# Graph network in four stages: first activations by tile, x behind the adjacency's transfers, weighing after the first message pass, and a new last tail

### What is the reference?

```python
h = relu(layernorm(x));  x = x + (adj.T @ h) / adj.sum(0)[:, None]
h = relu(layernorm(x));  x = x + relu((D1 @ (adj + I) @ D1 @ h) @ w1)     # D1 = diag((deg + 1e-8) ** -0.5)
h = relu(layernorm(x));  x = x + relu(D2 @ (adj + I) @ D2 @ (h @ W.T + b))
h = relu(layernorm(x))
u = h
for _ in range(3):
    v = mlp_uv(adj @ u)      # three layers, leaky relu of slope 0.01
    u = mlp_vu(adj @ v)
x = x + v                    # so five products with adj count
```

### What was edited?

- x: rows 0 to 127 are a transfer of their own, and their normalisation goes ahead of that of rows 128 to 511; the other seven blocks of x are issued by SyncE between the ring's pieces instead of by ScalarE.
- Convolutions: GpSimd, in place of VectorE, adds the sums to x (`add_conv`), in order with its additions of the identity to the ring's pieces. The later steps of the tail move by one slot.
- conv2 no longer turns the normalised rows nor weighs them. The normalised rows are the operand of the first message pass, and that pass's tail multiplies its sums by the first weight, one product of 512 columns for each half, ahead of its two other layers.
- End: the last four pieces are summed for half 0 first and then for half 1; the tail of half 0 begins while half 1 is summed, and half 1 goes on in two quarters of 256 columns with three stores.

```diff
--- before.py
+++ after.py
...
+X_BEHIND = (1, 4, 7, 9, 12, 15, 18)
...
-            for p, kind, end in ((1, "conv1", "message_end"), (2, "conv2", "conv1_end"), (3, "uv", "conv2_end"),
-                                 (4, "vu", "uv_end"), (5, "uv", "vu_end"), (6, "vu", "uv_end"), (7, "last", "vu_end")):
+            for p, kind, end in ((1, "conv1", "message_end"), (2, "conv2", "conv1_end"), (3, "uv_first", "conv2_end"),
+                                 (4, "vu", "uv_first_end"), (5, "uv", "vu_end"), (6, "vu", "uv_end"), (7, "last", "vu_end")):
                 base = p * SC
                 superchunk(base, p, 0, tails[end](base - 1, SC - 1))
                 rest(base, p, kind)
-            run(None, tails["last"](8 * SC - 1, SC - 1))
             last_tail()
...
-            load_x(eng, 0)
+            load_x(eng, 0, 0, 1)
+            load_x(eng, 0, 1)
...
+                    if s == 0 and k in X_BEHIND:
+                        load_x(eng, 1 + X_BEHIND.index(k))
...
-            load_x(eng, 1)
-            load_x(eng, 2)
-
...
-                if j + 3 < HALVES:
-                    load_x(eng, j + 3)
                 eng.wait_ge(normed[j % 2], o + j // 2 + 1)
-                eng.activation(h0[:, j * TH:(j + 1) * TH, 0:P], rows[:, j % 2, :, :], ACT.Relu).then_inc(h0_ready, 1)
+                q = 1 if j == 0 else 0
+                eng.activation(h0[:, j * TH + q:(j + 1) * TH, 0:P], rows[:, j % 2, q:, :], ACT.Relu).then_inc(h0_ready, 1)
+
+            def first_tile():
+
+                eng.wait_ge(tile_normed, 1)
+                eng.activation(h0[:, 0, 0:P], rows[:, 0, 0, :], ACT.Relu).then_inc(tile_ready, 1)
+
+            first_tile()
...
+            def mlp_first(*more):
+                return lambda G, s: slots([(3, 3, copy_acc), (6, 7, biased(0, 0, weighed=False)), (10, 13, biased(1, 0)),
+                                           (16, 19, biased(2, 0)), *more], G, s)
+
+            def conv(d_inv, direct, *more):
+                return lambda G, s: slots([(3, 4, copy_acc), (6, 14, relu_scaled(d_inv)), (16, 24, norm_rows(direct)),
+                                           *more], G, s)
 
             def conv_end(d_inv, *more):
-                return lambda G, s: slots([(3, 4, copy_acc), (6, 12, relu_scaled(d_inv)), (14, 19, norm_rows(True)),
-                                           (17, 22, copy_norm), *more], G, s)
+                return lambda G, s: slots([(3, 4, copy_acc), (6, 12, relu_scaled(d_inv)), (15, 20, norm_rows(True)),
+                                           *more], G, s)
...
-                "conv1": conv(d_inv1, (23, 30, scale_hw(False))),
-                "conv1_end": conv_end(d_inv1, (20, 25, scale_hw(True)), (21, 26, scaled_hi)),
-                "conv2": conv(d_inv2, (21, 29, store_next(hw_done, conv_turn, conv_next_ready, 1))),
-                "conv2_end": conv_end(d_inv2, (20, 25, tail_hi(hw_done, conv_turn))),
+                "conv1": conv(d_inv1, True, (20, 28, copy_norm), (24, 30, scale_hw(False))),
+                "conv1_end": conv_end(d_inv1, (18, 22, copy_norm), (21, 25, scale_hw(True)), (22, 26, scaled_hi)),
+                "conv2": conv(d_inv2, False),
+                "conv2_end": conv_end(d_inv2, (18, 22, normed_end_hi)),
+                "uv_first": mlp_first((22, 25, mlp_store)), "uv_first_end": mlp_first((22, 25, mlp_hi)),
...
+                def active(i, a, b):
+                    eng.activation(end_rows(a, b), end_acc(a, b) if i == 0 else end_tail(a, b), ACT.Prelu,
+                                   bias=mb[:, i:i + 1], alpha=SLOPE).then_inc(end_active, 1)
+
+                eng.wait_ge(end_half_summed, 1)
+                active(0, *FIRST_HALF)
+                eng.wait_ge(end_lin, 1)
+                active(1, *FIRST_HALF)
+                eng.wait_ge(pieces_used, (END + 1) * PER)
+                active(0, *THIRD)
+                active(0, *FOURTH)
+                eng.wait_ge(end_lin, 2)
+                active(2, *FIRST_HALF)
+                eng.wait_ge(end_lin, 3)
+                active(1, *THIRD)
+                eng.wait_ge(end_lin, 4)
+                active(1, *FOURTH)
+                eng.wait_ge(end_lin, 6)
+                active(2, *THIRD)
+                eng.wait_ge(end_lin, 7)
+                active(2, *FOURTH)
+                eng.wait_ge(end_out, 3)
+                store_end(eng, *FOURTH).then_inc(quarter_stored, 16)
...
+            def first_tiles():
+
+                eng.wait_ge(tile_landed, 16)
+                eng.bn_stats(stats[:, 0, 0, :], xs[:, 0, :]).then_inc(tile_stats, 1)
+                eng.wait_ge(tile_stats, 1)
+                eng.bn_aggr(mean_var[:, 0, 0, :], stats[:, 0, 0, :]).then_inc(tile_stats, 1)
+                eng.wait_ge(tile_stats, 2)
+                eng.tensor_scalar(var_eps[:, 0, 0:1], mean_var[:, 0, 0:1, 1], LN_EPS, None, ALU.add).then_inc(tile_var, 1)
+                eng.wait_ge(tile_rstd, 1)
+                eng.tensor_scalar(rows[:, 0, 0, :], xs[:, 0, :], mean_var[:, 0, 0, 0:1], rstd[:, 0, 0:1],
+                                  ALU.subtract, ALU.mult).then_inc(tile_normed, 1)
+                eng.wait_ge(x_landed[0], 16)
+                for q in range(1, TH):
+                    op = eng.bn_stats(stats[:, 0, q, :], xs[:, q, :])
...
+                eng.wait_ge(rstd_ready[0], 1)
+                for q in range(1, TH):
+                    op = eng.tensor_scalar(rows[:, 0, q, :], xs[:, q, :], mean_var[:, 0, q, 0:1], rstd[:, 0, q:q + 1],
+                                           ALU.subtract, ALU.mult)
+                op.then_inc(normed[0], 1)
+
+            first_tiles()
...
-            def add_conv(h, G, s):
-
-                eng.wait_ge(relu_ready[h], G - SC + 1)
-                xt = xs[:, bass.ds(tile0(G, s, h), TH), :]
-                eng.tensor_tensor(xt, cols[:, h, :, :], xt, ALU.add).then_inc(x_updated[h], 1)
...
             def conv(*more):
-                return lambda G, s: slots([(7, 15, add_conv), (8, 16, stats_after), (9, 17, aggr_after),
-                                           (12, 20, shift_after), *more], G, s)
+                return lambda G, s: slots([(9, 17, stats_after), (10, 18, aggr_after), (13, 21, shift_after),
+                                           *more], G, s)
 
             def conv_end(*more):
-                return lambda G, s: slots([(7, 13, add_conv), (8, 14, stats_after), (9, 15, aggr_after),
-                                           (12, 17, shift_after), *more], G, s)
+                return lambda G, s: slots([(9, 15, stats_after), (10, 16, aggr_after), (13, 18, shift_after),
+                                           *more], G, s)
...
+                def add(a, b):
+                    xt = end_xs(a, b)
+                    eng.tensor_tensor(xt, end_tail(a, b).rearrange("p (q f) -> p q f", f=P), xt, ALU.add)\
+                       .then_inc(end_out, 1)
+
+                eng.wait_ge(end_lin, 5)
+                add(*FIRST_HALF)
+                eng.wait_ge(end_lin, 8)
+                add(*THIRD)
+                eng.wait_ge(end_lin, 9)
+                add(*FOURTH)
...
+            def add_conv(h, G):
+
+                eng.wait_ge(relu_ready[h], G - SC + 1)
+                xt = xs[:, tile0(G, G % SC, h):tile0(G, G % SC, h) + TH, :]
+                eng.tensor_tensor(xt, cols[:, h, :, :], xt, ALU.add).then_inc(x_updated[h], 1)
+
...
+                    if G >= SC:
+                        add_conv(0, G)
                     inv_root(0, norm_turn(G), rstd[:, 0, :])
                     for k in diagonal(s)[first:second]:
                         add_identity(p, k)
+                    if G >= SC:
+                        add_conv(1, G)
                     inv_root(1, norm_turn(G), rstd[:, 1, :])
...
             for h in range(2):
+                add_conv(h, 3 * SC - 1)
                 inv_root(h, norm_turn(3 * SC - 1), rstd[:, h, :])
...
+            def end_layer(i, a, b):
+                eng.matmul(end_tail(a, b), mw[:, i, :], end_rows(a, b), start=True, stop=True).then_inc(end_lin, 1)
+
+            def end_turn(a, b):
+                for q in range(a, b, P):
+                    op = eng.transpose(end_tail(q, q + P), end_rows(q, q + P), ident[:, :])
...
+            def end_tails():
+                eng.wait_ge(end_active, 2)
+                end_layer(2, *FIRST_HALF)
+                eng.wait_ge(end_active, 3)
+                end_layer(1, *THIRD)
+                eng.wait_ge(end_active, 4)
+                end_layer(1, *FOURTH)
+                eng.wait_ge(end_active, 5)
+                end_turn(*FIRST_HALF)
+                eng.wait_ge(end_active, 6)
+                end_layer(2, *THIRD)
+                eng.wait_ge(end_active, 7)
+                end_layer(2, *FOURTH)
+                eng.wait_ge(end_active, 8)
+                end_turn(*THIRD)
+                eng.wait_ge(end_active, 9)
+                end_turn(*FOURTH)
+
...
+                def end_pieces():
+
+
+                    for h in range(2):
```

(169 more changed lines are left out.)

26 lines of the change are left out of this document (13 added, 13 removed).

### What does the profiler show before the change?

How to read it: one execution, slowest core, us unless ns; L and a number is a source line. 1 busy time by engine, 2 the same in 40 slices (tenths; PEclk the granted TensorE clock), 3 DMA queues, 4 the chain that set the end, 5 groups by cost and what they waited for, 6 DMA issues and landing times.

```text
span 1574.1 us, 22461 instructions
## 1 busy us (share of the span) xinstructions
PE 1559.8 (99%) x7744; PEld 1316.1 (84%) x7744; DVE 1373.5 (87%) x1712; ACT 1265.9 (80%) x1713; POOL 145.6 (9%) x122
## 2 busy tenths in 40 slices
PE   7999999999999999999999999999999999999998
PEld 7999987888888888888888888888888888888886
DVE  5988899899988999888888889888898888888886
ACT  6877798789887888878888778787787787887875
POOL 2200143130421321000000000000000000000000
PEclk9999999999999999999999999999999999999999
DMA  9999999999999999999999999999999999999994
GB/s 364 325 354 322 320 348 377 354 348 334 329 318 327 331 332 345 339 324 329 327 330 333 323 326 325 332 334 333 318 330 328 327 335 321 328 329 324 355 349 137
DMA packets 149587, 518.00 MB, mean 329 GB/s; under 512 B 16208, under 2 KB 24400, under 8 KB 149472
## 3 DMA queue, kind: packets, MB, share of 16 engines
q1 hardware_dynamic: 141072, 512.03, 91.8%
q10 hardware_dynamic: 7920, 3.93, 0.9%
q0 software_dynamic: 480, 0.59, 0.2%
HBM read 514.40 MB, written 2.10 MB: 328 GB/s over the span
## 4 chain that ended last, share of the span: by engine, by line
PE 95%; DMA 2%; DVE 1%; ACT 1%; issue 0%; POOL 0%; SPq 0%; DVEq 0%; ACTq 0%; POOLq 0%
PE ps L977 26%; PE ps L964 25%; PE ps L967 25%; PE ps L933 6%; DMA xs<-in_x 2%; PE ps L1066 2%; PE ps L945 2%; PE ps L940 2%; PE ps L942 2%; PE ps L1049 1%; PE ps L1048 1%; PE ps L1047 1%; PE ps L1031 0%; PE ps L1024 0%; PE ps L1010 0%
## 5 line engine op out<-in xcount | busy, mean ns | idle before, releaser
L678 DVE TENSOR_TENSOR lo<-ring,hi 128x1024 fp32r<-128x1024 f32 x840 | 1003.5, 1229 | 135.6 <-ACT hi L423 109.5
L423 ACT ACTIVATE hi<-ring 128x1024 fp32r<-128x1024 f32 x840 | 827.8, 1055 | 28.6 <-POOL ring L890 14.9
L964 PE MATMUL ps<-hi,h_lo 128*128 128x512 f32 x1792 | 560.2, 394 | 0.0
L977 PE MATMUL ps<-lo,h_hi 128*128 128x512 f32 x1792 | 553.5, 390 | 0.2
L967 PE MATMUL ps<-hi,h_hi 128*128 128x512 f32 x1792 | 552.5, 390 | 0.0
L977 PEld LDWEIGHTS ps<-lo,h_hi 128*128 128x128 f32 x1792 | 335.1, 188 | 73.5 <-DVE lo L678 3.9
L967 PEld LDWEIGHTS ps<-hi,h_hi 128*128 128x128 f32 x1792 | 336.3, 188 | 70.9
L964 PEld LDWEIGHTS ps<-hi,h_lo 128*128 128x128 f32 x1792 | 330.0, 188 | 63.7 <-issue 0.3
L514 ACT ACTIVATE rows<-ps,mb 128x512 f32<-128x512 f32 x120 | 82.6, 689 | 131.7 <-PE ps L977 74.6
L933 PEld LDWEIGHTS ps<-kept,ring 128*128 128x128 f32 x1152 | 147.8, 194 | 18.4 <-issue 9.1
L933 PE MATMUL ps<-kept,ring 128*128 128x129 f32 x1152 | 149.0, 277 | 9.2 <-ACT kept L368 9.2
(11 more groups left out here) (104 smaller groups left out, 823.6 us busy)
## 6 DMA issues: line engine op xcount, KB each, us to landing
ring<-in_adj_t SPq DMA_DIRECT2D x840, 512.0 KB, 5.3
ring<-in_adj SPq DMA_DIRECT2D x128, 512.0 KB, 5.5
kept<-in_adj_t SPq DMA_DIRECT2D x8, 512.0 KB, 6.8
out<-xs ACTq DMA_DIRECT2D x8, 256.0 KB, 6.0
xs<-in_x ACTq DMA_DIRECT2D x7, 256.0 KB, 12.2
xs<-in_x SPq DMA_DIRECT2D x1, 256.0 KB, 3.8
mw<-in_L_gnn_uv_W POOLq DMA_DIRECT2D x3, 64.0 KB, 5.8
h_next<-in_L_gnn_vu_W POOLq DMA_DIRECT2D x2, 64.0 KB, 5.9
```

The lines of the kernel that those rows point to most:

```text
L423: eng.activation(hi[:, k % HI, :], piece_source(k, s, G), ACT.Copy).then_inc(hi_ready, 1)
L678: eng.tensor_tensor(lo[:, k % LO, :], piece_source(k, s, G), hi[:, k % HI, :].bitcast(F32), ALU.subtract).then_inc(lo_ready, 1)
L964: eng.matmul(acc(s % 2, h), b[:, k, :], hi[:, k % HI, h * BANK:(h + 1) * BANK], start=first, stop=False)
L977: op = eng.matmul(acc(s % 2, h), a[:, k, :], lo[:, k % LO, h * BANK:(h + 1) * BANK], start=False, stop=last)
```

### What were the times without the change?

| | |
|---|---|
| median of 3 runs | 1575.82 us (1575.55 to 1576.18) |
| profiled execution | 1575.87 us, span 1574.1 us |
| TensorE busy | 1559.8 us (99%), granted clock 1.00 |
| VectorE busy | 1373.5 us (87%) |
| ScalarE busy | 1265.9 us (80%) |
| GpSimd busy | 145.6 us (9%) |
| moved | 518 MB, 329 GB/s |
| chain that ended last | TensorE 95%, DMA 2%, VectorE 1%, ScalarE 1% |

### What was predicted before the run?

TensorE, busy 99% of the span, was taken as the bound, so only its idle time or lost work counts. Terms -2.4 (start) - 2.8 (conv2) - 1.8 (end) + 1.0 (GpSimd) = -6.0 us gave 1569.8 us, between 1566.0 and 1573.0.

### Did it help?

Change in run time: +0.23%.

The changed kernel takes 1579.72 us in the median of 12 runs (1578.94 to 1580.18), the kernel before 1576.12 us beside it: a ratio of 1.0023, 95% interval 1.0015 to 1.003. It is 3.6 us slower. The profiled execution took 1579.63 us, its span is 1577.8 us.

A forecast was written before the change was run, and what follows sets the result against it.

The forecast's parts named there:

- the term for the convolutions: Convolution tails: GpSimd's larger additions, queued behind identity additions, make VectorE's statistics late at times; charged 1 us in all.
- The slack: Convolution tails: VectorE has some pieces in hand, so GpSimd's lateness was charged only 1 us in all.
- The other side: Convolutions: each of 16 GpSimd additions loses TensorE 0.7 us, adding 11 us, about 1580 us; slower overall got 0.04.
- GpSimd's addition: Convolution tails: 128x128 additions took 8.76 us for four where pieces were landing; the new ones are four times as large.
- conv2's lost transposes: conv2: a half's four transposes hold TensorE for 0.35 us; dropping them in eight halves saves 2.8 us.
- the product with the first weight only moves: conv2 to the next pass: the product moves at nearly the same price, so it gives nothing.
- The start: Kernel start: one-tile steps and a smaller transfer landing about half a microsecond sooner let TensorE begin about 2.4 us earlier.
- are not short of data: Kernel start: the pieces following the first have their data in time, so the 2.4 us is kept.
- The end: Last tail and store: 4.4 us plus 2.6 us, less 0.9 us for the layer among the last products; 1.8 us saved.

### Why was the prediction wrong?

The kernel took 1579.72 us, 3.6 more than before, where 6.0 less were forecast. The main cause: the convolutions' tails were moved one slot later (a slot is the place in a superchunk's order of pieces at which a step of the tail is put) behind GpSimd's addition, and this, with the addition itself, made TensorE wait. With the additions back on VectorE and the old slots, and all else as changed, the kernel took 1571.32 us: 8.4 us less than the changed kernel and 4.8 less than the one before. Of the 8.4 us, 5.1 to 5.9 are the slots (1577.20 us with VectorE adding at late slots) and 2.5 to 3.3 the engine (1574.59 us with GpSimd adding at old slots). Half of the 8.4 us lay in one chain of steps: with only the second weight of half 1, the copy ahead of it and the bias behind it put back by one slot in conv1, the kernel took 1575.66 us, 4.1 us less.

- **The step that failed** is the term for the convolutions, +1 us for GpSimd's lateness. The waits cost 11.4 us: 6.45 in conv1, where TensorE's work did not change, and 4.95 in conv2. The moved slots had no price at all. The prediction asked when the sums are in x, and not what stands behind each moved step. In conv1, half 1, TensorE's second weight went from slot 27 to 28 and VectorE's bias from 28 to 29, but ScalarE's scaling stayed at 30. In the first of these tails ScalarE had already waited 3.57 us there without harm, since it was that far ahead of TensorE; at 4.53 us TensorE's next weight load waited 0.73 us for ScalarE's rounded piece and then 0.51 us for VectorE's remainder of it.
- **The slack** was looked for in VectorE, said to have some pieces in hand, and was not there. In the two convolution passes the weight loads waited 11.8 us for VectorE's remainders and 6.1 us for ScalarE's rounding, against 3.9 and nothing before; ScalarE in turn waited 22.5 us for GpSimd's additions of the identity (14.9 before).
- **The other side**, about 1580 us if each of the 16 additions on GpSimd cost TensorE 0.7 us, met the measured time by luck. Its reason holds for a third of the 8.4 us: the additions cost 2.5 to 3.3 us, 0.2 us each.
- **GpSimd's addition** was feared because its additions of the identity took 8.76 us for four. That row was not slow work or pieces still landing: 5.05 us of it are the first of the four, whose piece had landed 0.07 us before it began and which ended only when VectorE had formed four remainders back to back. Alone such an addition took 0.45 us; the additions to x, four times as large, took 1.28 to 2.32 us each.
- **conv2's lost transposes** were put at 2.8 us, 0.35 us a group of four, read from the group's start to the next matmul's. The price was higher: where nothing waits, a piece with such a group behind it and the piece after it take 1.72 + 1.47 us instead of 2 x 1.36, so the group costs 0.47 us, and eight cost 3.8 us. That the product with the first weight only moves was right: it cost 0.91 us a half before and 0.89 in the next pass. Together 4.0 us are saved where nothing waits (11.1 in conv2, less 7.1 in the next pass).
- **The start**: the first tile landed 1.9 us sooner (half a microsecond was forecast) and TensorE began 3.5 us earlier, held then by the first piece of the adjacency; 1.6 us were left of it at the second pass (2.4 forecast). That the later pieces "are not short of data" overlooked x: its third block, now issued between the ring's pieces, reached VectorE at 13.6 us (9.7 before), and a normalisation queued behind it held up piece 4. Moving that one step of VectorE brought piece 4 forward by 1.64 us but the second pass by only 0.26, since from piece 16 on VectorE is the limit (busy 25.99 of 26.13 us).
- **The end** was right, size by size: 1.8 us were forecast and 1.76 measured. The tail took 4.6 us (4.4 forecast), the store 2.4 (2.6), and the layer among the last products cost 0.90 (0.9).

With the measured sizes the sum is -1.6 for the start, -0.3 for the superchunk after it, -4.0 for weighing later, -1.8 for the end and +11.4 for the waits: +3.7 us. Of the 11.4 us, 3.0 remain in conv2 with the additions on VectorE and the old slots. For 1.7 of them the trace names VectorE: in the superchunk with conv2's third tail the matmuls left would allow 45.08 us, VectorE's work is 45.41, and the superchunk took 46.80. So a part of what conv2 gave up on TensorE could not come back as time, whoever adds. How much of this is VectorE's work and how much its order was not separated, and the cause of the other 1.3 us stays open.

### What carries over to other kernels?

In a program with fixed slots, a step moved by one slot moves the wait of every engine behind it, so go along the chain to the step that was not moved, and compare its old wait with the lead that this engine has over the critical one. Work dropped from the critical engine is worth only what the next engine leaves: VectorE's 45.3 us in one superchunk of 47.9 us left room for at most 2.6 of the 2.8 us that TensorE gave up, and 1.1 came. When matmul ends are modelled, look for TensorE's lost time in the waits of its weight loads and in the length of equal stretches, not in its busy share. Work taken off an engine is relief only if the engine that takes it over does not hold the first one up.

### What did the runs show of the hardware?

GpSimd and VectorE held each other up. In the changed kernel GpSimd's additions of the identity (128x128) took 0.45 to 0.46 us with VectorE idle. 38 began while one of VectorE's remainder operations ran: 35 of them took 0.60 to 1.52 us and ended 0.31 to 0.33 us after that remainder, one that began within 0.01 us of the remainder's start took 0.47 us, and two are told of below. The reverse holds too: a remainder takes 1.22 us alone, and the 12 that began during GpSimd's addition to x, other than in its last 0.1 us, took 1.47 to 2.32 us and ended 1.08 or 1.09 us after the addition. One of these pairs, in GpSimd's and VectorE's timelines in conv2 of the changed kernel:

```profile
536.67 1.30 POOL L1029 TENSOR_TENSOR xs<-cols,xs 128x512 f32<-128x512 f32 x1
```

```profile
536.93 2.13 DVE L795 TENSOR_TENSOR lo<-ring,hi 128x1024 fp32r<-128x1024 f32 x1 [0.54 <-ACT hi L475]
```

The remainder ends at 539.06, 1.09 us after the addition's end at 537.97: nearly one whole remainder, as if it had begun only then. The first addition of the identity in the second superchunk of each convolution fared worst. In all seven traces it began 0.07 us after its piece had landed, took 3.5 to 5.2 us while VectorE formed three to five remainders back to back, and ended 0.32 us after the last of them. In conv2 of the kernel before (timelines of GpSimd and of all engines):

```profile
464.81 5.05 POOL L890 TENSOR_TENSOR ring<-ring,ident 128x128 f32<-128x128 f32 x1 [26.25 <-DMA ring<-in_adj_t]
```

```profile
464.92 4.63 DVE L678 TENSOR_TENSOR lo<-ring,hi 128x1024 fp32r<-128x1024 f32 x4
```

The four remainders end at 469.55, the addition at 469.86. Why GpSimd was let in after one remainder elsewhere, and not here, is not shown.

So taking 11.7 us of additions off VectorE left its busy time where it was: 1373.0 us, and 1372.9 with the additions on VectorE at the same late slots. The Trainium skill, page "SBUF — State Buffer", section "SBUF: two separate sides", says that GpSimd, when it reads SBUF, and a VectorE operation with two inputs in SBUF share a pair of ports, that whichever starts first holds it for its whole instruction, and that the other is blocked; these rows agree with it. No run here shows the ports themselves.
